# Half Gram blocks in two passes, with u made from two forms of the weight product

### Which function is being tuned?

```python
# x: 32 batches of 256 nodes x 512 features; adj: 256 x 256
z_l = x @ W_lang.T;  z_g = x @ W_grav.T;  v = x @ W_V.T
zn  = z_l / norm(z_l)
A_l = maximum(zn @ zn.T, 0) * not_eye
d2  = maximum(sq + sq.T - 2 * (z_g @ z_g.T), 0)     # sq: row sums of z_g * z_g
A_g = exp(-d2 / (2 * sigma**2)) * not_eye
K   = w_l * row_normalised(A_l * adj) + (1 - w_l) * row_normalised(A_g * adj)
x   = layernorm(x + (K @ v) @ W_O.T)
```

### Which lines change?

The items c0, c1 (in front of l0) and d0, d1 (in front of g0) are new in OPENING and TURNOVER, two for each weight matrix: TensorE transposes the off-diagonal blocks of H's high half and VectorE copies them into the unused block places of the same tile, which then holds A's high half. The whole diagonal blocks (not scaled by 0.5) are written by a third ScalarE copy for each item of a and b, into free places of the low half. The projection makes u from x's high half with H's high and low halves, and from x's low half with A's high half: 2 passes over the 2 or 3 blocks of a column, and one over all four, which is 36 matmuls a matrix in place of 30. The half Gram takes x's high half alone, with u's high and low halves: 8 matmuls in place of 12.

```diff
+MIRRORED = (((0, 1, 3), (1, 2, 4)), ((2, 3, 4), (3, 0, 1)))
+FREE_ROW = (3, 0, 0, 1)
...
             def half_product_high(order, name):
...
+                nc.scalar.activation(dst[:, LO, FREE_ROW[i], own], ring[:, bank, own], ACT.Copy).then_inc(hi_ready, 1)
...
+            def mirrored(order, name):
+                dve.wait_ge(ring_full, order.filled(name))
+                bank, dst, at = order.bank(name), half2["cd".index(name[0])], 0
+                for k, lo, hi in MIRRORED[int(name[1])]:
+                    ins = nc.vector.tensor_copy(dst[:, HI, k, lo * P:hi * P], ring[:, bank, at:at + (hi - lo) * P])
+                    at += (hi - lo) * P
+                ins.then_inc(ring_free, 1)
...
+            def mirror(order, *wanted):
+                for name in wanted:
+                    which = "cd".index(name[0])
+                    bank, src, at = claim(order, name, "ab"[which] + "3"), half2[which], 0
+                    for k, lo, hi in MIRRORED[int(name[1])]:
+                        for j in range(lo, hi):
+                            ins = nc.tensor.transpose(ring[:, bank, at:at + P],
+                                                      src[:, HI, j, k * P:(k + 1) * P].bitcast(F32), ident[:])
+                            at += P
+                    ins.then_inc(ring_full, 1)
             def projection(order, name, par):
-                product(order, name, lambda h, k: w[:, h, k, j * P:(j + 1) * P], lambda h, k: xT2[1 - par][:, h, k],
-                        COLUMNS[j], "t3", "ab"["lg".index(name[0])] + "3")
+                bank = claim(order, name, "t3", "cd"[which] + "1")
+                for k in COLUMNS[j]:
+                    for h in (HI, LO):
+                        nc.tensor.matmul(ring[:, bank], w[:, h, k, of], xT[:, HI, k],
+                                         start=(k == COLUMNS[j][0] and h == HI), stop=False)
+                for k in range(ND):
+                    whole = w[:, HI, k, of] if k != j else w[:, LO, FREE_ROW[j], of]
+                    ins = nc.tensor.matmul(ring[:, bank], whole, xT[:, LO, k], start=False, stop=(k == ND - 1))
+                ins.then_inc(ring_full, 1)
             def half_gram(b, c):
-                        for l, r in PASSES:
-                            ins = nc.tensor.matmul(gram[:, i], xT2[par][:, l, k, i * P:(i + 1) * P],
+                        for r in (HI, LO):
+                            ins = nc.tensor.matmul(gram[:, i], xT2[par][:, HI, k, i * P:(i + 1) * P],
                                                    uT2[:, r, k, :, b * C:(b + 1) * C],
-                                                   start=(n == 0), stop=(n == 3 * ND - 1), skip_group_check=True)
+                                                   start=(n == 0), stop=(n == 2 * ND - 1), skip_group_check=True)
```

More of the change, by code:

```diff
@@ L720 @@
 COLUMNS = ((0, 1, 2), (1, 2, 3), (2, 3), (3, 0))
+MIRRORED = (((0, 1, 3), (1, 2, 4)), ((2, 3, 4), (3, 0, 1)))
+FREE_ROW = (3, 0, 0, 1)
 LATEST = (0, 2, 1, 3)
 BANKS = 4
-OPENING = ("a0", "a1", "a2", "a3", "t0", "t1", "t2", "t3", "b0", "b1", "b2", "b3",
-           "l0", "l2", "l1", "l3", "g0", "g2", "g1", "g3")
+OPENING = ("a0", "a1", "a2", "a3", "t0", "t1", "t2", "t3", "b0", "b1", "b2", "b3", "c0", "c1",
+           "l0", "l2", "l1", "l3", "d0", "d1", "g0", "g2", "g1", "g3")
 ATTEND = ("r0", "v0", "r1", "v1", "h0", "v2", "v3", "h1")
@@ L733 @@
             "a0", "a1", "a2", "a3", "b0", "b1", "b2", "b3",
-            "k0", "l0", "k1", "l2", "k2", "l1", "k3", "l3", "g0", "g2", "g1", "g3", "o0", "o1", "o2", "o3")
+            "k0", "c0", "c1", "l0", "k1", "l2", "k2", "l1", "k3", "l3", "d0", "d1", "g0", "g2", "g1", "g3",
+            "o0", "o1", "o2", "o3")
 SHORT = ATTEND + ("k0", "k1", "k2", "k3")
 def halves(names):
-    return sum({"r": 0, "k": 0, "a": 2, "b": 2}.get(n[0], 1) for n in names)
+    return sum({"r": 0, "k": 0, "c": 0, "d": 0, "a": 3, "b": 3}.get(n[0], 1) for n in names)
 class Order:
@@ L976, in _ @@
                     half_product_high(FIRST, name)
-                else:
+                elif name[0] not in "cd":
                     high(FIRST, name, 1)
@@ L1094, in _ @@
                     half_product_low(FIRST, name)
+                elif name[0] in "cd":
+                    mirrored(FIRST, name)
                 else:
@@ L1104, in lows, with mirrors @@
                             low(order, name, par)
+                def mirrors(*wanted):
+                    for name in wanted:
+                        if name in names:
+                            mirrored(order, name)
                 def diagonals(b, c):
@@ L1220, in turn @@
                 residual(0)
+                mirrors("c0", "c1")
                 lows("l0")
@@ L1228, in turn @@
                 row_moments(1)
-                lows("l3", "g0", "g2", "g1", "g3", "o0", "o1", "o2", "o3")
+                lows("l3")
+                mirrors("d0", "d1")
+                lows("g0", "g2", "g1", "g3", "o0", "o1", "o2", "o3")
                 if "a0" in names:
@@ L1275, in projection @@
             def projection(order, name, par):
-                w, j = half2["lg".index(name[0])], int(name[1])
-                product(order, name, lambda h, k: w[:, h, k, j * P:(j + 1) * P], lambda h, k: xT2[1 - par][:, h, k],
-                        COLUMNS[j], "t3", "ab"["lg".index(name[0])] + "3")
+                which, j = "lg".index(name[0]), int(name[1])
+                w, xT, of = half2[which], xT2[1 - par], slice(j * P, (j + 1) * P)
+                bank = claim(order, name, "t3", "cd"[which] + "1")
[7 more added lines that the diff above has]
+                ins.then_inc(ring_full, 1)
             half_products(FIRST, 0)
-            for name in OPENING[12:]:
-                projection(FIRST, name, 1)
+            for which in range(2):
+                mirror(FIRST, *("cd"[which] + i for i in "01"))
+                for name in OPENING[12:][6 * which + 2:6 * which + 6]:
+                    projection(FIRST, name, 1)
             def turn(u, par, names, layer):
@@ L1374, in turn @@
                 attend(0)
+                if "c0" in names:
+                    mirror(order, "c0", "c1")
                 projections("l0")
@@ L1380, in turn @@
                 attend(3)
-                projections("l3", "g0", "g2", "g1", "g3")
+                projections("l3")
+                if "d0" in names:
+                    mirror(order, "d0", "d1")
+                projections("g0", "g2", "g1", "g3")
                 if "o0" in names:
```

### What does the profiler show before the change?

One profiled execution on the slowest core, in us unless ns is written; L12 is line 12 of the kernel. 1 busy time (PEld: TensorE's weight loads), 2 busy tenths in 40 slices (PEclk: granted clock), 3 DMA queues, 4 the chain that ended last, 5 costly groups with the idle time before them and its releaser, 6 DMA issues.

```text
span 2024.0 us, 33916 instructions
## 1 busy us (share of the span) xinstructions
PE 1976.0 (98%) x10560; PEld 1671.2 (83%) x10560; DVE 1361.4 (67%) x4168; ACT 930.8 (46%) x1898; POOL 469.6 (23%) x493
## 2 busy tenths in 40 slices
PE   6999999999999999999999999999999999999998
PEld 5888888886888888888888888788888888888886
DVE  6888888886566666666666665566666656666665
ACT  4777777775333343333333433333334334333333
POOL 4877878783000000000000000000000000000000
PEclk9999999999999999999999999999999999999999
DMA  2223333352311212112111121211121221121111
GB/s 85 105 101 117 104 114 104 114 189 87 104 63 62 73 68 81 68 62 83 62 62 62 64 71 54 104 63 63 62 73 62 74 82 62 63 82 63 62 42 63
DMA packets 82900, 161.04 MB, mean 80 GB/s; under 512 B 4203, under 2 KB 4971, under 8 KB 82828
## 3 DMA queue, kind: packets, MB, share of 16 engines
q1 hardware_dynamic: 82828, 160.26, 22.7%
HBM read 109.91 MB, written 50.33 MB: 79 GB/s over the span
## 4 chain that ended last, share of the span: by engine, by line
issue 70%; POOL 5%; POOLq 0%; ACT 0%; ACTq 0%
POOL l_rstd L945 2%; POOL l_rn L941 2%; POOL l_nmr L947 0%; POOLq L937 0%; POOLq L944 0%; POOLq L946 0%; POOLq L940 0%; ACT l_s L1008 0%; ACTq L775 0%; POOL l_expo L934 0%; POOL l_unread L936 0%; POOLq L113 0%
## 5 line engine op out<-in xcount | busy, mean ns | idle before, releaser
L1308 PE MATMUL wide<-l_uT,l_xT 128*128 128x512 f32 x1536 | 380.1, 397 | 0.0
L1248 PE MATMUL l_ring<-l_wvo,l_xT 128*128 128x512 f32 x1536 | 371.2, 394 | 0.0
L1248 PEld LDWEIGHTS l_ring<-l_wvo,l_xT 128*128 128x128 f32 x1536 | 283.8, 188 | 56.4
L1308 PEld LDWEIGHTS wide<-l_uT,l_xT 128*128 128x128 f32 x1536 | 281.6, 188 | 55.7 <-issue 0.5
L1048 DVE TENSOR_TENSOR l_uT<-l_ring,l_uT 128x512 fp32r<-128x512 f32 x256 | 177.0, 691 | 206.7 <-ACT l_uT L954 206.0
L954 ACT ACTIVATE l_uT<-l_ring 128x512 fp32r<-128x512 f32 x256 | 152.5, 596 | 329.7 <-PE l_ring L1248 329.7
L1248 PE MATMUL l_ring<-l_xT,l_wl 128*128 128x512 f32 x960 | 238.9, 390 | 0.0
L1248 PE MATMUL l_ring<-l_xT,l_wg 128*128 128x512 f32 x960 | 222.8, 389 | 0.0
L945 POOL TENSOR_TENSOR l_rstd<-l_ve,l_expo 128x2 f32<-128x2 f32 x64 | 44.1, 690 | 757.3 <-DVE l_nmean L1196 757.3
L1248 PEld LDWEIGHTS l_ring<-l_xT,l_wl 128*128 128x128 f32 x960 | 180.3, 188 | 38.3
L1248 PEld LDWEIGHTS l_ring<-l_xT,l_wg 128*128 128x128 f32 x960 | 180.2, 188 | 37.4
(11 more groups left out here) (139 smaller groups left out, 3016.4 us busy)
## 6 DMA issues: line engine op xcount, KB each, us to landing
l_x_tr<-out_x SPq DMA_DIRECT2D x32, 1024.0 KB, 5.4
l_x_res<-out_x SPq DMA_DIRECT2D x32, 1024.0 KB, 5.4
out_x<-l_s SPq DMA_DIRECT2D x64, 512.0 KB, 2.8
a_x_in<-in_x SPq DMA_DIRECT2D x32, 512.0 KB, 3.3
a_x_res<-in_x SPq DMA_DIRECT2D x32, 512.0 KB, 3.3
out_x<-a_yout SPq DMA_DIRECT2D x32, 512.0 KB, 2.8
l_stage_a<-in_wl SPq DMA_DIRECT2D x2, 1024.0 KB, 7.8
l_stage_b<-in_wg SPq DMA_DIRECT2D x2, 1024.0 KB, 10.9
```

The costliest lines, as they stand in the source:

```text
L1248: ins = nc.tensor.matmul(ring[:, bank], lhs(l, k), rhs(r, k), start=(n == 0), stop=(n == 3 * len(ks) - 1))
L1308: ins = nc.tensor.matmul(gram[:, i], xT2[par][:, l, k, i * P:(i + 1) * P], uT2[:, r, k, :, b * C:(b + 1) * C], start=(n == 0), stop=(n == ...
```

### What were the times without the change?

| what | value |
|---|---|
| median of three runs | 2027.93 us (2027.58 to 2028.88) |
| the profiled execution's own time | 2025.83 us |
| its span in the profile | 2024.0 us |
| TensorE matmul, busy | 1976.0 us (98%), 10560 matmuls |
| VectorE, busy | 1361.4 us (67%) |
| ScalarE, busy | 930.8 us (46%) |
| half Gram matmuls (L1308) | 1536 |
| projection matmuls (L1248, with l_wl and with l_wg) | 960 and 960 |
| mean granted TensorE clock | 0.997 of full speed |

### What was predicted before the run?

TensorE was taken to bound the kernel where the change acts, without staying full: -28 (matmuls) + 14 and 22 (waits) + 4 (transposes) + 8 (copies) = +20 us, so 2047 us, range 2024 to 2058.

### Did it help?

The edit cost 2.5% of the run time.

| what | before | after |
|---|---|---|
| median | 2027.76 us (4 runs, 2027.36 to 2028.88) | 2078.7 us (4 runs, 2077.24 to 2080.26) |
| ratio, with its 95% interval | | 1.025 (1.0233 to 1.0268) |
| span of the profiled execution | 2024.0 us | 2077.7 us |

What follows compares the result with a forecast made beforehand.

Steps and rivals of the forecast that it cites:

- the slack of VectorE's chain: At the second column norms of the pair shown: they stand at 775.99, their power ends at 775.18, 0.8 us of slack.
- slower, as forecast: Whole kernel: slower by over 0.2%, chance 0.75; the sum was +20 us.
- The waits and copies: Added time: 14 and 22 us for two waits in the pairs, 4 us for transposes, 8 us for projections awaiting VectorE's copies.
- The matmuls: TensorE, per pair: Gram loses 16 matmuls, projections gain 12; at 0.22 us over 32 pairs, 28 us less if TensorE stayed full.
- The two waits in every pair: TensorE waits in the first half Gram and at the second column norms: 14 and 22 us in all.
- The first half Gram's wait for the last low half of u: First half Gram's last third: needed at load 7 instead of load 10, about 0.45 us a pair, 14 us in all.
- that of the second column norms: TensorE arrives 2.6 us sooner, VectorE's chain only about 1.1 us: wait of about 0.7 us a pair, 22 us in all.
- Transposes and copies at the start of each layer: 24 new transposes, 4 us with all four groups; projections wait 2 us behind each group for VectorE's copies, 8 us.
- The rival on the other side: VectorE's and ScalarE's chain closes its idle time, neither wait appears, 2012 us; faster by over 0.2% had chance 0.14.

### Why the prediction came out too low

The forecast was 2047 us, the kernel before plus 20 us (2027.9 and 20 make 2048, a slip of 1 us); 2078.7 us was measured.

**The main cause of the 51 us.** VectorE runs the pairs of batches in a loop of two pairs. In the changed kernel every jump back to the top of that loop stopped VectorE for 4.3 to 5.3 us, at 12 places; the column norms hang on the diagonals that VectorE reads first in a pair, and the half Grams in front of them had become too short to cover the stop, so TensorE waited 3.0 to 3.9 us. These 12 pairs took 49.1 to 51.9 us where the others took 45.6, which sums to 50.5 us. With nothing but 48 idle VectorE instructions added ahead of the loops, so that the loops lie elsewhere in the stream, the pairs with a jump back took 45.6 us too and the kernel 2029.65 us: 49 us less.

**The step that failed** was to read one pair of the first layer (759 to 805 us) as all 32, so that a stop at the loop's jump back stood in the sum at nothing. For that pair the slack of VectorE's chain was read rightly. But in the second layer of the kernel before, VectorE already stood still for about 4.2 us at each jump back. A pair became only 0.2 to 0.9 us longer by it then, so nothing in the costliest rows pointed there; the list of VectorE's waits had it, as 21.0 us of "issue" in 5 waits. The stop was about as long with either Gram (4.0 to 4.6 us in the kernel before, 4.2 to 4.7 us in the same kernel with its half Grams cut from 12 matmuls to 8 and nothing else), and the shorter Gram takes away the slack over it: with that cut alone the six pairs of the second layer that begin with a jump back took 46.4 to 47.2 us where the others took 42.9 us. The prediction also did not ask whether the added instructions would move the loops: with 8 instructions added and nothing else, the kernel before got such stops in its first layer too, and took 2031.48 against 2027.32 us. So of the 50.5 us in the changed kernel, the 24.2 us of the second layer come from stops that the trace before already had, and the 26.3 us of the first layer from stops that came with the moved code.

**That it became slower, as forecast, is luck.** The waits and copies from which that was forecast leave the kernel 2.3 us slower without the stop, 0.1%, and not 20 us.

**The matmuls** were forecast at 28 us less (4 fewer a pair at 0.22 us). That holds: with the half Gram shortened alone a pair went from 45.83 to 42.87 us, and with the 12 matmuls of the longer projections on top it has 45.60 us. That is 0.227 us for each of these 12, and 29 us for the 4 fewer in 32 pairs.

**The two waits in every pair** were rightly placed and too dear. The first half Gram's wait for the last low half of u was forecast at 0.45 us and shows as 0.48 us of idle time; that of the second column norms at 0.7 us, and shows as 0.52 us. They were taken as 36 us in all. The half Gram shortened alone gained 2.96 us a pair where 16 matmuls of 0.227 us make 3.64 us, so the two cost about 0.68 us together, some 22 us in all: behind a wait TensorE's weight loads follow each other faster for a moment (two took 0.30 us, not 0.44 us), and part of the idle time is won back.

**Transposes and copies at the start of each layer** were forecast at 12 us. The pair that ends the first layer, in which the second layer's copies are made, went from 76.71 to 83.77 us and the one behind it from 46.04 to 46.77 us; two waits of 2.1 us for the copies stand in the first. In the first layer the second pair starts 8.2 us later, of which 2.6 us are the first projections' 12 matmuls. With the 0.23 us that an ordinary pair gained put beside each, this is about 14 us.

Put together with measured sizes, 29 us less, 22 us and 14 us more, the sum is 7 us slower. The kernel before itself loses 2.9 us at its six stops, which the changed kernel with its loops moved does not have, so 4 us are left for that one; it measured 2.3 us slower than before (0.6 to 4.5 us by its interval). What lifts it to 51 us is the stop at the jump back.

**The rival on the other side**, that VectorE's and ScalarE's chain closes up and the time falls to 2012 us, did not come about: both waits stood in the pairs without a jump back as well, also with the loops moved.

**What the stop is.** One queue of instruction fetches moved 49 packets of 8 KB before, 80 after, 79 with 8 instructions added to the kernel before, and 20 with the changed kernel's loops moved by 48; the first three have stops at 6, 12 and 12 jumps, the last has none, which is about 5 packets a stop. The trace also has the packets' times. One begins inside every stop of these kernels, about 2.0 us before the stop ends (at 729.40 us in the changed kernel's stop from 727.09 to 731.40 us), and with the loops moved none begins between 606 and 1180 us nor between 1372 and 1963 us, where the twelve jumps back lie. So code is fetched again at such a jump. The Trainium skill, Runtime: NRT & Kernel Launch, section Instruction fetch mechanics, says: "A taken branch whose target isn't in the current 2-page window forces a DMA fetch of the target page before execution can continue". The trace agrees with a fetch of that kind, with stops of 4.0 to 5.3 us. Counted in the compiled program, a loop is 291 VectorE instructions long; without stops it began at instruction 443, 499 or 1037, with stops at 451, 973, 981 or 989. Pages of 256 instructions, as that section of the Trainium skill has them, would fit these seven if some 30 instructions stand ahead of the program; no run here shows those 30.

### What carries over to other kernels?

A loop's jump back can hold an engine for some microseconds (4.0 to 5.3 us here), and whether it does can hang on a few instructions far ahead of it (8 here): compare the first pass of a loop's body with the later ones, and look for idle time put down to "issue" at the top of loops, on the engines off the critical path too. Before work is taken from the bounding engine, find the longest delay that this work covers in any pass of the loop, not in one that happens to be undisturbed. When a change moves the time by far more than its parts, move the code alone, by some idle instructions, before the parts are blamed.

### What did the runs show of the hardware?

Eight instructions of VectorE, a memset of one column each, turned six jumps without a stop into six with one of 4.1 to 4.5 us; 48 instructions turned twelve stops into none.

TensorE's granted clock fell in 8 of the 12 long pairs, each time late in a wait for the column norms or just after it; these waits lasted 2.96 to 3.94 us. In the longest pair, after a wait of 3.94 us, it stood at 0.50, the lower level of 1.2 GHz, and later again at 1.00:

```profile
1021.40:1027.00 5.60, 5.60 (x21) 5.02 (x21) 4.58 (x17) 2.66 (x7) 0.00 (x0) 0.50 0.01 1
1030.00:1060.00 30.00, 30.00 (x143) 24.96 (x142) 19.62 (x51) 10.79 (x18) 1.76 (x4) 1.00 0.09 33
```

The four long pairs with a full clock waited up to 3.4 us, took 49.1 to 49.5 us and had a second wait of 1.25 us at the second column norms; the slower TensorE of the eight others did not have that wait, and they took 49.5 to 51.9 us. On average the eight took 0.8 us more than the four; that makes 6 us in all, an estimate of what the clock added within the 50.5 us.
